# Expert attention: the product of queries and keys behind all four value products of a step

## The edit

The product of queries and keys of step g + 4 moves behind the fourth value product on TensorE and in the turn of the banks. Its copy on ScalarE moves behind the second head's exponentials and the rounding of the rotated rows; its cosine product on VectorE moves behind the fourth mix. No instruction is added or removed.

```diff
-            order += values_of[0:2] + ahead + values_of[2:4] + extra_jobs(g)
+            order += values_of + ahead + extra_jobs(g)
...
                     across(g + 3)
                 if ahead:
                     mix(g + 1, 0, 1)
-                if g + 4 < STEPS:
-                    along(g + 4)
-                if ahead:
                     mix(g + 1, 1, 0)
                 between(g, 1)
                 if g + 3 < STEPS:
                     qk_low(g + 3)
                 if ahead:
                     mix(g + 1, 1, 1)
+                if g + 4 < STEPS:
+                    along(g + 4)
                 between(g, 2)
...
                 values_high(g)
-                if g + 4 < STEPS:
-                    copy_qk(g + 4)
                 if g + 1 < STEPS:
                     exponent(g + 1, 1)
                 if g + 3 < STEPS:
                     qk_high_part(g + 3)
+                if g + 4 < STEPS:
+                    copy_qk(g + 4)
...
                     values(g + 1, 0, 1)
-                if g + 4 < STEPS:
-                    project_qk(g + 4)
                 if g + 1 < STEPS:
                     values(g + 1, 1, 0)
                     values(g + 1, 1, 1)
+                if g + 4 < STEPS:
+                    project_qk(g + 4)
```

## What the kernel has to compute

```python
def _moe_attn(x, Wq, Wk, Wv, Wo, Wsel_v, Wsel_o):
    q = _rope(jnp.einsum('bsd,hdp->bhsp', x, Wq))
    k = _rope(jnp.einsum('bsd,hdp->bhsp', x, Wk))
    gv = _gate(x, Wsel_v)
    v = jnp.einsum('bsd,bhse,hedp->bhsp', x, gv, Wv)
    att = jax.nn.softmax(jnp.einsum('bhsp,bhtp->bhst', q, k) / np.sqrt(P), axis=-1)
    o = jnp.einsum('bhst,bhtp->bhsp', att, v)
    ...
```

## Baseline

| what | value |
|---|---|
| profiled execution | 2934.92 us |
| its span | 2933.1 us |
| TensorE (PE) busy over the span | 2789.0 us, 95% |
| VectorE (DVE) busy over the span | 2523.1 us, 86% |
| GpSimd (POOL) busy over the span | 1406.4 us, 48% |
| expert stage: 128 copies of the product of queries and keys, first and last start | 747.2 and 2012.4 us |

### Its profile

How to read it: one execution, slowest core, us unless ns; L and a number is a source line. 1 busy time by engine, 2 the same in 40 slices (tenths; PEclk the granted TensorE clock), 3 DMA queues, 4 the chain that set the end, 5 groups by cost and what they waited for, 6 DMA issues and landing times. The chain is left out here.

```text
span 2933.1 us, 61334 instructions
## 1 busy us (share of the span) xinstructions
PE 2789.0 (95%) x23617; PEld 1986.1 (68%) x23617; DVE 2523.1 (86%) x4174; ACT 1560.3 (53%) x3741; POOL 1406.4 (48%) x1537
## 2 busy tenths in 40 slices
PE   7999999999599999999999999998999999999998
PEld 5777777776355555555555555554888888888887
DVE  7888888888699999999999999996887887888876
ACT  6787777777244454545445545454343343443433
POOL 2443444444267777777777777776022221222222
PEclk9999999999899999999999999999999999999999
DMA  3111111110111111111111111116988787887882
GB/s 116 48 36 50 55 36 48 47 45 29 38 48 46 46 50 48 45 49 48 45 48 44 42 42 46 44 37 173 221 195 193 186 197 180 196 201 172 204 201 56
DMA packets 111266, 267.57 MB, mean 91 GB/s; under 512 B 18176, under 2 KB 63872, under 8 KB 94592
## 3 DMA queue, kind: packets, MB, share of 16 engines
q1 hardware_dynamic: 110976, 263.66, 35.5%
HBM read 211.16 MB, written 35.65 MB: 84 GB/s over the span
## 5 line engine op out<-in xcount | busy, mean ns | idle before, releaser
L111 PE MATMUL b_shared<-expert_weights,inputT 128*128 128x512 f16 (+1 forms) x3264 | 737.0, 374 | 38.1 <-DVE b_mixed L1117 28.7
L111 PE MATMUL c_acc<-output_weights,c_scaled 128*128 128x256 f16 x4096 | 680.5, 274 | 0.0
L111 PEld LDWEIGHTS b_shared<-expert_weights,inputT 128*128 128x128 f16 x3264 | 304.5, 98 | 391.2 <-DVE b_mixed L1117 50.0
L111 PE MATMUL c_acc<-expert_weights,c_scaled 128*128 128x256 f16 x2048 | 560.4, 274 | 4.6 <-DVE c_scaled L1663 4.6
L1775 ACT CAST c_scaled<-c_gated 128x1024 f16<-128x1024 f32 x256 | 259.1, 1012 | 501.4 <-DVE c_gated L1656 288.5
L1270 ACT ACTIVATE b_probs<-b_pair,b_neg_max 128x256 f32<-128x256 f32 x512 | 240.2, 479 | 484.8 <-DVE b_neg_max L1124 484.8
L325 POOL TENSOR_SCALAR a_probs<-a_probs,a_inv_sum 128x256 f32<-128x256 f32 x512 | 258.0, 524 | 436.8 <-DVE a_inv_sum L388 436.8
L951 POOL TENSOR_TENSOR b_partial<-b_mixed 128x512 f32<-128x512 f32 x256 | 351.6, 1374 | 191.9 <-DVE b_mixed L1117 177.9
L111 PEld LDWEIGHTS c_acc<-output_weights,c_scaled 128*128 128x128 f16 x4096 | 402.2, 98 | 49.4 <-issue 0.3
L1663 DVE TENSOR_TENSOR c_scaled<-c_gated,c_scaled 128x1024 f16<-128x1024 f32 x256 | 312.1, 1219 | 99.7 <-ACT c_scaled L1775 95.4
L1117 DVE TENSOR_TENSOR b_mixed<-b_shared,b_gate 128x512 f32<-128x512 f32 x512 | 347.4, 679 | 6.1 <-PE b_shared L111 5.9
(11 more groups left out here) (139 smaller groups left out, 5065.8 us busy)
## 6 DMA issues: line engine op xcount, KB each, us to landing
expert_weights<-gateT_scratch SPq DMA_DIRECT2D x256, 512.0 KB, 11.8
b_crossed<-b_plain SPq DMA_DIRECT2D x512, 32.0 KB, 1.9
headsT_scratch<-b_headsT SPq DMA_DIRECT2D x64, 256.0 KB, 2.8
expert_weights<-headsT_scratch SPq DMA_DIRECT2D x32, 512.0 KB, 11.5
a_raw_next<-in_b_weights SPq DMA_DIRECT2D x16, 656.0 KB, 4.0
b_raw_next<-in_c_wo SPq DMA_DIRECT2D x16, 512.0 KB, 4.0
a_x_in<-in_x SPq DMA_DIRECT2D x16, 256.0 KB, 2.9
a_ctx_raw<-in_ctxT SPq DMA_DIRECT2D x16, 256.0 KB, 4.2
```

Source lines behind the costliest of these rows:

```text
L111: mm = nc.tensor.matmul(out, lhs(a), rhs(b), start=(first and n == 0), stop=(last and n == len(PASSES) - 1))
```

## Measured

Change in run time: +3.1%.

The changed kernel takes 3028.01 us (median of four runs, 3023.34 to 3029.48) against 2936.39 us before (median of four): a ratio of 1.0307, interval 1.0289 to 1.0325, slower by some 92 us. All of it lies in the expert stage: the 128 copies of the product of queries and keys now start from 748.5 to 2109.6 us, 10.72 us a step instead of 9.96.

The account below looks back on a forecast made before the run. The limit in the expert stage was taken to change between TensorE and VectorE from step to step. A gain of 15 us and a loss of 10 us summed to -5 us: 2930.5 us, range 2917 to 2944.

Parts of the forecast that it names:

- every product, copy and multiplication keeps its length: Expert stage: the change adds and removes no instruction and lengthens none; the sum has no term for it.
- a block of 0.68 us: VectorE's cosine product leaves its place between the mixes, so the third and fourth mixes end about 0.68 us earlier.
- The rotation sum's wait for GpSimd: VectorE's wait for GpSimd's scaling of the crossed rows, 0.58 us each, 27 us in all; half counted as gain, about 15 us.
- The input transposes: At an image's end they wait for the fourth mix, no longer the third: 0.7 us later, 14 images, 10 us lost.
- The copy and the crossing transfers: At an image's end they start some 2 us later, with several microseconds before they are needed; no cost counted.

## Looking back

### Why the prediction was wrong

The change cost 92 us (3028 against 2936); forecast was a gain of 5. The main cause: VectorE's low part of queries and keys (the rotated rows minus their rounding, both in SBUF) lost its distance to the second mix. GpSimd's first half sum, which adds two halves of what the first two mixes wrote and takes 1.27 us from the second mix on, now runs while the low part wants to start, and the low part is held until it ends: 1281 ns instead of 782, 63.8 us over 128 steps, and another 31 us of waiting for ScalarE's rounding, since the low part also comes sooner than its input. With only the low part moved behind the fourth mix the kernel took 2944 us, 84 us less than the changed kernel, the banks and TensorE's order being those of the change.

The Trainium skill says, on the page "SBUF — State Buffer", section "Who interferes with whom", that a VectorE instruction with two inputs in SBUF contends with a GpSimd instruction that reads SBUF and not with one that only writes it. The Trainium skill says in the last section of that page, "Summary: rules for kernel authors", that of such two the second one to issue is blocked until the first has finished. The traces agree: the low part ended 0.55 us after the half sum whether it had started 0.57 us after it (1.25 us long, in the changed kernel) or 0.07 us (1.75 us long, with ScalarE's rounding moved ahead), and beside a GpSimd instruction that only writes zeros it took 0.68 us.

Point by point:

- The forecast said that every product, copy and multiplication keeps its length, and its sum had no term for a longer one. This is the step that failed: the low part went from 782 to 1281 ns. The cosine product was treated as a block of 0.68 us that can stand anywhere in VectorE's list. It was also what kept the low part out of the half sum's time. The trace of the kernel before held a hint: the low part's durations, on one shape, went from 660 to 1248 ns, with a median of 782.
- The rotation sum's wait for GpSimd should shrink, by about 15 us net: it fell from 31.0 to 9.0 us, and the sum's own time by 7 us. The wait shrank as forecast, and by more than was counted, but not because the fourth mix came earlier: it now starts 2.87 us after the second one (1409.71 to 1412.58) where it had been 2.51 (1412.06 to 1414.57), as hold and wait of the low part stand in front of it. By the order of VectorE's list, what gives GpSimd time is the cosine product, which now stands between the fourth mix and the next rotation sum, and the gates' longer arithmetic; no run takes them apart. The gain of some 29 us was outweighed.
- The input transposes should start later at an image's end, for 10 us: TensorE's wait there grew from 4.9 to 21.6 us, and VectorE's idle time ahead of its work on the turned probabilities from 41.9 to 58.6 us. Right in kind, too small by 7 us. With hold and late rounding both taken out of the changed kernel (zeros in place of the first half sum, ScalarE rounding first) TensorE's wait was 13.5 us, 8.6 more than before and near the forecast; the rest comes with the longer low part ahead of the fourth mix. With the low part behind the fourth mix the wait was 4.9 us again, with the same banks.
- The copy and the crossing transfers start later without cost: this held in the changed kernel, within a few us: GpSimd's scaling waited 17.6 us for the transfers in the whole stage (11.4 before), and VectorE's cosine product 5.5 us for the copy (0.9 before). The long low part, which pushes the cosine product back, seems to have given it room: with hold and late rounding taken out, the cosine product waited 37.6 us for the copy, against 11.0 in the kernel before with the same half sum filled with zeros.
- TensorE's waits for mixes ahead of the moved product, 79.2 us in the whole trace, look like a fault of the bank turn. They are a consequence: with VectorE's order alone changed and the old banks the kernel took 3048 us and TensorE waited 78.1 us for mixes ahead of its value products; with the new banks and the low part behind the fourth mix it waited 32.9 us ahead of the moved product, against 28.7 us ahead of value products before the change.

The account of VectorE in the expert stage, after minus before: low part +63.8 us, all idle time ahead of it +24.5 (31.2 against 6.7, of which 0.4 had been for the rounding), the wait at the image's end +16.7, rotation sum -6.9 and its wait -22.0, together 76.1 us. The arithmetic of the gates adds some 28 us, the normalisation and its wait take off 9. That makes 95 us, against 94.6 us by which the span grew. The agreement is rough: neighbouring instructions overlap by 0.08 us in the trace, and items of about 1 us are left out. The mixes kept their length (679 and 681 ns).

What stays open: hold and wait overlap, and at the images' ends TensorE's clock fell as well (told in the last section), so the 92 us can't be divided between them exactly. With zeros in place of the first half sum the changed kernel fell by 69 us, but the kernel before by 28 us, to 2909; with the rounding first as well, the changed one took 2931 us, 22 us above that. No run splits these 22 us; the two traces differ in the cosine product's wait for the copy (37.6 against 11.0 us) and in TensorE's wait ahead of the input transposes (13.5 against 5.1 us), and what each is worth is not shown.

### What to carry to other kernels

An instruction that reads two tiles in SBUF on VectorE has a place relative to GpSimd's reads as well as to its own inputs (0.68 us free, 1.25 to 1.75 us held in these traces): before moving anything ahead of it, look on the timeline at what GpSimd does in the new place. A hold shows as a longer instruction and not as a wait, so compare mean, minimum and maximum of one group before and after. Removing the wait that shows next to a hold can give nothing: with the rounding moved ahead the wait of 31 us went and the instruction grew by 37 us.

### What the hardware showed beyond that

The hold goes both ways. In the kernel before, the gates' arithmetic began right behind the fourth mix, ahead of the second half sum, and GpSimd was the one that was held: the half sum that started 0.16 us behind that arithmetic at 1415.17 us took 1.65 us, and the mean of all half sums was 1374 ns. After, the cosine product stands there, the half sum starts first, and it is VectorE that is held: the half sums have 1270 ns (26.5 us less over 256), while the first instruction of the gates' arithmetic went from 410 to 1112 ns on average.

At an image's end TensorE's granted clock fell to a mean of 0.66 from 1385 to 1395 us, between its two levels of 1.2 and 2.4 GHz; TensorE had waited 2.22 and 1.52 us there. Across an image's end of the kernel before, from 1423 to 1433 us, it was 1.00. In stretches of 5 us from 760 us to the end of the stage, those with a clock under 0.95 all lie before 875 us in the kernel before, while in the changed kernel they return with nearly every image up to 1910 us. With the low part behind the fourth mix none lies behind 880 us. The input transposes from 1200 to 1700 us took a median of 421 ns each instead of 273. So a part of the loss at the images' ends is TensorE's own slower work; how much is not shown.
